# Matmuls of the identity in TensorE's waits, in a decoder layer with routed experts

### Which function is being tuned?

```python
def reference(x, ctx, Wq, bq, Wk, bk, Wv, bv, Wo, bo, Wx, bx, Wg, W1, W2):
    x = x + causal_attention(layernorm(x))            # 16 heads of 16, RoPE
    z = layernorm(x)
    align = softmax((z @ Wx.T + bx) @ (ctx @ Wx.T + bx).T)
    x = x + align @ ctx                               # ctx: 8 x 361 x 256
    xt = layernorm(x).reshape(800, 256)
    probs = softmax(xt @ Wg)                          # 8 experts
    # each expert takes its 100 likeliest tokens; of those that took a token the likeliest keeps it,
    # a token that none took goes to its likeliest expert
    e = routed(probs)
    return x + probs[:, e] * (gelu(xt @ W1[e]) @ W2[e])
```

### Which lines change?

A helper issues `n` float32 matmuls of the identity with its first 112 columns into a PSUM bank whose next tenant overwrites them. It is called in five places, for certain sequences only: 4 before the transposes of the first sequence's queries, 5 before the transposed maxima of the first and of the second sequence, 6 before the query and key projection of the third, 9 before the transposes of the second norm of the first, and 10 before TensorE waits for the code of the experts, ahead of the first expert tile. In three of the stages the wait for the bank now comes ahead of the wait for the data, and the helper's matmuls stand between the two.

```diff
+            def kept_busy(held, n):
+
+                for _ in range(n):
+                    mm(held[:, 0:112], idf[:], idf[:, 0:112], start=True, stop=True)
+
...
             def q_and_k(b):
                 if b == 0:
                     pe.wait_ge(ld["wqkv"], 32)
+                vacated(b, (z3T_kept, 1, -7), (ph_made_b, 1, -3), (rope_step, 1, -1))
+                kept_busy(bank[4], {2: 6}.get(b, 0))
                 pe.wait_ge(z1T_kept, b + 1)
-                vacated(b, (z3T_kept, 1, -7), (ph_made_b, 1, -3), (rope_step, 1, -1))
...
             def q_transposed(b):
                 vacated(b, (x2_ready, 1, -5), (ph_made_a, 1, -2), (qT_kept, 1, -1))
+                kept_busy(bank[3], {0: 4}.get(b, 0))
                 stack_transposed(b, 0, bank[3]).then_inc(qT_made, 1)
...
             def maxima_transposed(b):
-                pe.wait_ge(np_ready, b + 1)
                 vacated(b, (ph_made_b, 1, -1), (oT_kept, 1, -2), (npT_kept, 1, -1))
                 if b == 0:
                     pe.wait_ge(m_kept, 1)
+                kept_busy(bank[5], {0: 5, 1: 5}.get(b, 0))
+                pe.wait_ge(np_ready, b + 1)
...
             def z2_transposed(b):
+                vacated(b, (max_made_b, 1, 2), (c_kept, 1, -1), (z2T_kept, 1, -1))
+                kept_busy(bank[0], {0: 9}.get(b, 0))
                 pe.wait_ge(z2_ready, b + 1)
-                vacated(b, (max_made_b, 1, 2), (c_kept, 1, -1), (z2T_kept, 1, -1))
                 transposed(bank[0], z2).then_inc(z2T_made, 1)
...
             pe.wait_ge(w_low[0], 2 * E)
             pe.wait_ge(w_low[1], 2 * E)
+            kept_busy(bank[0], 10)
             pe.wait_ge(eid_ready, 1)
```

### What does the profiler show before the change?

One profiled execution on the slowest core, in us unless ns is written; L12 is line 12 of the kernel. 1 busy time (PEld: TensorE's weight loads), 2 busy tenths in 40 slices (PEclk: granted clock), 3 DMA queues, 4 the chain that ended last, 5 costly groups with the idle time before them and its releaser, 6 DMA issues.

```text
span 259.0 us, 5566 instructions
## 1 busy us (share of the span) xinstructions
PE 189.4 (73%) x1839; PEld 134.4 (52%) x1839; DVE 142.9 (55%) x350; ACT 120.8 (47%) x232; POOL 146.9 (57%) x258
## 2 busy tenths in 40 slices
PE   0877859797699989999697985200424999999970
PEld 0345344464556758586556663100213887888750
DVE  4457654767358795957366451799581234433320
ACT  3144645963948786979474332300001443444410
POOL 4179847893958999996954521700147773213331
PEclk9999986999779999999977798555555799999997
DMA  6940354547092242424214011000006683100000
GB/s 168 245 131 0 117 197 135 181 147 248 4 292 101 53 147 69 131 38 161 50 68 131 14 51 49 0 0 0 3 0 177 194 168 81 37 32 17 3 0 1
DMA packets 12761, 23.56 MB, mean 91 GB/s; under 512 B 3010, under 2 KB 8465, under 8 KB 12734
## 3 DMA queue, kind: packets, MB, share of 16 engines
q1 hardware_dynamic: 10062, 17.89, 23.2%
q0 software_dynamic: 1792, 4.49, 6.8%
q10 hardware_dynamic: 880, 0.82, 1.1%
HBM read 20.66 MB, written 3.47 MB: 93 GB/s over the span
## 4 chain that ended last, share of the span: by engine, by line
PE 45%; issue 14%; POOL 14%; DVE 14%; DMA 7%; SPq 2%; ACT 2%; POOLq 0%; DVEq 0%; ACTq 0%
PE pair L1394 10%; PE pair L1403 8%; PE pair L1096 5%; DVE pT L975 3%; DVE top L973 3%; DMA bias<-biases_dram 3%; DMA w_in<-w_dram 3%; PE pair L1248 2%; PE pair L1125 2%; PE pair L1210 2%; POOL rstd L445 2%; PE pair L1111 2%; PE pair L1185 2%; PE pair L1262 2%; PE pair L1129 2%
## 5 line engine op out<-in xcount | busy, mean ns | idle before, releaser
L1394 PE MATMUL pair<-ctxT,w1h 128*128 128x128 f16 x224 | 26.4, 226 | 2.1 <-issue 1.4
L579 POOL DMA_INDIRECT out_dram<-ctxN,row_out x12 | 12.2, 1016 | 25.0 <-DVE ctxN L1060 24.7
L1394 PE MATMUL pair<-ctxT,w1l 128*128 128x128 f16 x112 | 24.3, 226 | 0.0
L747 ACT CAST ctxT<-pair 128x256 f16<-128x256 f32 x14 | 5.2, 372 | 38.1 <-PE pair L1383 38.1
L1096 PE MATMUL pair<-wqkv,z1T 128*100 128x512 f32 x32 | 20.2, 767 | 2.4 <-ACT z1T L609 1.5
L1403 PE MATMUL pair<-w2h,ctxT 128*128 x112 | 20.8, 272 | 1.5 <-DVE ctxT L1064 1.3
L593 ACT ACTIVATE z<-xs,nmr,rstd 100x256 f32<-100x256 f32 x24 | 13.8, 597 | 16.3 <-POOL nmr L447 13.7
L1060 DVE SCALAR_TENSOR_TENSOR ctxN<-pair,gate,ctxN 128x256 f32<-128x256 f32 x12 | 5.8, 484 | 25.3 <-PE pair L1403 25.3
L1394 PEld LDWEIGHTS pair<-ctxT,w1h 128*128 x224 | 16.4, 101 | 5.2 <-issue 3.6
L442 POOL TENSOR_TENSOR veps<-mv,eps 100x1 f32<-100x1 f32 x24 | 6.1, 256 | 22.8 <-DVE mv L771 22.6
L751 ACT ACTIVATE ctxT<-pair 128x512 f32<-128x512 f32 x14 | 8.4, 597 | 22.9 <-PE pair L1394 22.9
(11 more groups left out here) (231 smaller groups left out, 583.9 us busy)
## 6 DMA issues: line engine op xcount, KB each, us to landing
w_in<-w_dram SPq DMA_DIRECT2D x16, 512.0 KB, 4.3
ctxT<-ctx_t_dram SPq DMA_DIRECT2D x4, 722.0 KB, 4.3
ctxN<-ctx_n_dram SPq DMA_DIRECT2D x8, 256.0 KB, 4.7
ctxN<-ctx_n_dram SPq DMA_DIRECT2D x4, 210.0 KB, 6.0
table<-z ACTq DMA_DIRECT2D x8, 100.0 KB
table<-xs SPq DMA_DIRECT2D x8, 100.0 KB
wqkv<-wqkv_t_dram SPq DMA_DIRECT2D x2, 384.0 KB, 4.7
xs<-x_dram SPq DMA_DIRECT2D x1, 600.0 KB
```

The lines of the kernel that those rows point to most:

```text
L579: nc.gpsimd.indirect_dma_start(out_rows, bass.IndirectOffsetOnAxis(row_out[:, t:t + 1], 0), rows[t][:, 0:D], None, bounds_check=B * S - 1, ...
L1394: last = mm(bank[1][:, f * SLOT:(f + 1) * SLOT], chunk(wp, b, n * F + f * 128, 128), xp[1 - k][:, n], start=(n == 0 and wp is w1hb and xp ...
```

### How long did it take before?

| | us |
|---|---|
| time, median of 3 runs | 260.69 (260.25 to 261.88) |
| time of the profiled execution | 260.76 |
| its span | 259.0 |
| TensorE matmuls busy | 189.4 (73%) |
| TensorE weight loads busy | 134.4 (52%) |
| GpSimd busy | 146.9 (57%) |
| VectorE busy | 142.9 (55%) |
| ScalarE busy | 120.8 (47%) |

### What was predicted before the run?

The prediction took TensorE to set the pace only in part of the stretch, with waits elsewhere. Saving 2.2 us, less 1.2 at the norm, plus 0.5 at the experts made 1.5 us: 259.2 us, range 256.8 to 262.0.

### What happened to the run time?

The kernel now needs 1.4% more time.

The changed kernel is slower: 263.17 us against 261.28 us, medians of 12 runs each, and a ratio of 1.014 with a 95% interval of 1.0098 to 1.0182. The comparison leaves out executions more than 1.5% above the fastest of their kernel, which are six of the twelve before (fastest 257.92) and none of the changed one's (fastest 260.42); the medians of all executions differ by 1.9 us, 0.7%. The two profiled executions took 260.76 us before and 263.07 after, with spans of 259.0 and 261.3.

What follows compares the result with a forecast made beforehand.

Steps and rivals of the forecast that it cites:

- 1 us gained in the fill: Stages ahead of the experts: 2.2 us saved around the fourth projection, 1.2 us lost at the norm, about 1 us left.
- 0.5 at the experts: First expert tile: if the clock rises earlier, its 2.75 us becomes 1.78, gaining about 0.5 us.
- 3 us for the ten at half clock: Ahead of the first expert tile: the ten run in the wait for the first gather, about 3 us.
- a delay of 1 us: At the experts: the ten added matmuls delay the first transposes by about 1 us.
- absorbed by waits: Fill before 37.9 us: added matmuls cost little, since the fourth projection waits for ScalarE's copy anyway; six take about 1.1 us.
- 2.2 us saved at the fourth projection and behind it: Fourth sequence's query and key projection: a held clock saves about 1.8 us there and some 0.4 in later pieces.
- 1.2 taken back by the nine at the norm: Second norm, at 50.70 without a wait: nine matmuls take about 1.7 us, less a short wait behind, costing 1.2.
- 1 us passed on: Fill's remaining gain, about 1 us, reaches ScalarE's wait at 63.40 through the queue that loads the next weights.
- The way to the other side: Clock falls at 39 us anyway; nine matmuls and late gather cost 1.2 and 1 us: 262.8 us; no separate chance given.

### Why was the prediction wrong?

It said 259.2 us, 1.5 below before: 1 us gained in the fill and 0.5 at the experts. The kernel came out slower, with 263.17 us against 261.28. Both terms failed, and the one at the experts turned into the loss.

**The main cause of the loss is the ten matmuls ahead of the first expert tile.** They start when the routing's last matmuls, which make the gates, end, at 194.8 us, and last 4.42 us in the changed kernel's trace, while the first gathered rows had landed at 196.7 in the kernel before; so the first transposes come at 199.0 instead of 196.85. From the end of the gates' matmuls to the first tile's product with the second weight the trace shows 10.6 us before and 12.9 after. The ten put alone into the kernel before made it 0.7% slower (interval 0.2 to 1.2%) and that distance 11.8 us. Four in their place, which end before the gather lands, gave 10.7 us. The whole change with four at that place gave 10.6 us and took 1.0005 of the time before (0.9961 to 1.0049). The cost is the overrun past the gather.

**The step that failed at the experts is the size of one added matmul.** The prediction took 3 us for the ten at half clock, about 0.3 us each, which is near the pace of the float32 transposes of the trace before (0.68 us for two of 128 columns). But such a transpose is one instruction in the trace, and an added float32 matmul is two (the ten are twenty). Measured was 0.44 us each at half clock (4.42 us for ten) and 0.23 at full (2.1 us for nine). So the delay of the first transposes was 2.1 us and not 1.

**The gain that was to pay for the delay came only in part or not at all.** The prediction let the clock rise early enough for the first tile's 2.75 us to become 1.78, and counted 0.5 us of gain behind a delay of 1 us; the tile's 0.97 us would only have paid that delay back, and no row stands behind the 0.5. In three traces with ten, the first tile took 2.64 to 2.66 us. In the first trace of the change the clock stayed at 0.50 until about 204, as without the ten. In two others (the ten alone, and the change run again) it rose while the ten ran, which shortened them to 3.8 us, but then TensorE stood nearly idle while ScalarE and VectorE split the first tile (with the ten alone, busy 0.16 us of the stretch from 198 to 199), and the clock was back at 0.50 during the first tile. With the ten alone the lift gave back 0.5 us behind the first transposes, 0.4 of it ahead of the tile's matmuls. A row of twenty-four lifted the clock too, and it fell again during the first tile, so that the second paid. The Trainium skill, in "TensorE: Matmul & The Clock Gate" (Part 1: The HAM clock gate), says of the start of a kernel that the number of slow matmuls before the rise varies from run to run of one kernel. The traces show the like in the middle of one, with the same ten lasting 4.42 us in one execution of the change and 3.76 in another.

**In the fill the mechanism was right and the sum was not.** The prediction had the added matmuls ahead of 37.9 us absorbed by waits, the clock held up, 2.2 us saved at the fourth projection and behind it, 1.2 taken back by the nine at the norm, and 1 us passed on. The clock held: 1.00 instead of 0.58 between 38 and 45 us, with the fill's matmuls alone as with the whole change, and the fourth projection took 1.94 us instead of 3.73. The matmuls ahead were absorbed with the fill's matmuls alone, where that projection started at 38.81 us against 39.25 before; in the first trace of the change, where the clock had dipped earlier, it started at 40.19. What failed is the size of the sum. With the fill's matmuls alone the chain behind the projection was 1.5 us ahead and not 2.2 (42.50 us against 44.03), since it now waited for the rows of the transposed maxima, which landed at 42.37. The nine at the norm took 2.1 us instead of 1.7, because the price of one was too low here as well, and at the transposed maxima behind them nothing was left (51.61 us against 51.55).

ScalarE's cast of the second expert's weight, to which the 1 us was to pass on, did start 0.6 us earlier. But its load was issued 0.3 us later than before (56.38 against 56.04) and was quicker (6.4 us against 7.3), so this lead did not come by the way that the prediction named. It was lost in a slow stretch that the change does not touch: from 60 to 80 us the clock was 0.74 against 0.83, it rose some 2 us later, and the output projection there started at 77.06 us instead of 76.30. The time with the fill's matmuls alone was 0.9995 of before (0.9949 to 1.004). Whether these matmuls make the later rise more likely is not shown.

**The way to the other side that the prediction named**, a clock that falls at 39 us anyway and leaves the nine and the gather's delay as bare cost, 262.8 us, was near in time by luck: the clock held there, and the experts alone made the loss.

**What stays open** is the exact size. The change measured 1.014 (1.0098 to 1.0182) at first and 1.0041 (0.9993 to 1.0089) when it was run again; by the medians of all executions the two lie closer, 1.9 and 1.1 us, or 0.7 and 0.4%. Single traces place 1.3 to 2.3 us behind the gates. One source of that spread is seen, the clock's rise within the ten in some executions and not in others; it accounts for 1 us. Whether it was rarer in the first comparison than in the second, only more traces could tell.

### What carries over to other kernels?

Filler work in a wait is free only while it ends before the wait would have: cost it at the clock that it will run at, and compare its end with the landing of what is waited for. Here four matmuls fitted and ten did not. Price it by an instruction of its own kind and type: the transposes that served as the measure here are one instruction each, the added matmuls two. A faster clock is worth something only if dense work follows at once; here most of it was lost at a hand-over between engines. And a gain in one stage of a pipeline has to be followed along what the next stages wait for: of 2.2 us forecast here, 1.5 arrived one stage on, and the added matmuls there took all of it.

### What did the runs show of the hardware?

- Matmuls of the identity, whose results nobody reads, do lift the clock: in a row of twenty-four starting at 193.96 it rose at about 198.6 us, and the rest of the row ran at full speed. A row of ten was lifted before its end in two executions and not in a third.
- The lift is given up without any long pause of TensorE: behind the ten alone it was busy 0.16 and 0.41 us in two stretches of 1 us, with no wait over 1.1 us, the clock fell within the third stretch (0.77), and it was at 0.50 in the fourth.
- The clock can dip without any change nearby, and not only in a pause: in the changed kernel it was 0.79 between 22 and 30 us with TensorE busy throughout, and 0.79 it was in the kernel before with only the ten at the experts, while the kernel before showed 1.00 there.
